# Plane 0 released on its own, VectorE's row work reordered, and normalised rows kept as three phase planes

## The edit

The normalised buffer xn holds, for each row, three contiguous planes (columns 0, 3, 6, ...; 1, 4, ...; 2, 5, ...) where it held the columns in their order. ScalarE writes them with two activations per image in place of one. TensorE's products into y plane 0 wait for the ReLU that reads plane 0 (a new semaphore, plane0_read), no longer for both ReLUs; VectorE's writes of y planes 1 and 2 wait for both. VectorE's step is cut into finer parts, with one order for steps with two chains and another for the rest. At the start there are six slots for statistics halves in place of four (two of them in chain 1's x buffer, whose first loads move to steps 6, 9 and 12), part of the statistics is worked out before the last image is in, and the first normalisation is shared out differently between ScalarE and VectorE. Stores are issued one step later in program order, and TensorE's warm-up products go from 5 to 3.

```diff
-        xn = per_chain(lambda n: sb(n, [C, NS, R, G * ROW]), "xn")
+        xn = per_chain(lambda n: sb(n, [C, NS, R, M, S]), "xn")
...
-            return xn[c][:, k % NS, r, ROW * lo:ROW * hi].rearrange("p (s m) -> p m s", m=M)
+            return xn[c][:, k % NS, r, :, K * lo:K * hi]
...
+        def image_planes(c, k, b):
+            rows = xr[c][:, k % XS, b, :].rearrange("p (r w) -> p r w", w=W)
+            at = K * b
+            return ((rows[:, :, 0:W:M], xn[c][:, k % NS, :, 0, at:at + U]),
+                    (rows[:, :, 1:W].rearrange("p r (k m) -> p r m k", m=M)[:, :, 0:2, :],
+                     xn[c][:, k % NS, :, 1:M, at:at + U - 1]))
...
+        FIRST_NORM = ((0, 2), (4, 6))
...
-                    pe.wait_ge(positive_ready[lane], step)
+                    pe.wait_ge(plane0_read[lane], step)
...
-                    rows, rows_n = image_rows(c, k, b)
-                    last = nc.scalar.activation(rows_n, rows, ACT.Identity,
-                                                scale=norm[c][:, g % 2, 0, b:b + 1],
-                                                bias=norm[c][:, g % 2, 1, b:b + 1])
-                if end == G or (c == 0 and k == 0):
+                    for rows, rows_n in image_planes(c, k, b):
+                        last = nc.scalar.activation(rows_n, rows, ACT.Identity,
+                                                    scale=norm[c][:, g % 2, 0, b:b + 1],
+                                                    bias=norm[c][:, g % 2, 1, b:b + 1])
+                if end == G:
                     last.then_inc(norm_ready[c], 1)
+                return last
...
-                                     by_image(y_ps[lane][:, 0, 0:S])[:, lo:hi, 0:U], ACT.Relu)
+                                     by_image(y_ps[lane][:, 0, 0:S])[:, lo:hi, 0:U],
+                                     ACT.Relu).then_inc(plane0_read[lane], 1)
...
+            FIRST_LOADS = (6, 9, 12)
             sp.wait_ge(weights_step, WEIGHT_STEPS)
-            load(1, 2)
-
+            for slot in range(SLOTS, FIRST_SLOTS):
+                sp.wait_ge(stat_taken[slot], uses[slot])
             for step in range(STEPS):
                 for c in CHAINS:
                     taken = taken_in(c, step)
@@ -315,14 +327,16 @@
                     if at and at[1] == AGGREGATE and at[0] + 2 < GROUPS:
                         for j in range(2):
                             load_half(c, at[0] + 2, j)
-                    n = step - LEAD * c
-                    if 0 <= n < ROWS:
-                        k, part = divmod(n, R)
-                        if part == R - 2 and k >= 1 and k - 1 + XS < ALL_CHUNKS:
-                            load(c, k - 1 + XS)
-                        if part == R - 1:
-                            store(c, k)
-
+                for c in CHAINS:
+                    k, part = divmod(step - LEAD * c, R)
+                    if part == 0 and 0 < k <= ALL_CHUNKS:
+                        store(c, k - 1)
+                    if part == R - 2 and 0 < k <= ALL_CHUNKS - XS:
+                        load(c, k - 1 + XS)
+                if step in FIRST_LOADS:
+                    load(1, FIRST_LOADS.index(step))
...
+            for first, end in FIRST_NORM:
+                normalise(0, 0, first, end).then_inc(first_norm_ready, 1)
...
+                if b == taken[-1]:
+                    channel_stats(0, 0, end=False)
...
-            def take_middle(lane, step):
+            def outer_outputs(lane, step):
                 _, _, lo, hi = work(lane, step)
                 one, minus = plus_one[lane][:, lo:hi, :], by_image(minus_ps[:, 0:S])[:, lo:hi, 0:U]
                 t1, t2 = part[lane][:, 0, lo:hi, :], part[lane][:, 1, lo:hi, :]
-                y_0, y_1, y_2 = (by_image(y_ps[lane][:, j, 0:S])[:, lo:hi, :] for j in range(M))
-                two = y_0[:, :, 0:U]
+                two, y_1, y_2 = (by_image(y_ps[lane][:, j, 0:S])[:, lo:hi, :] for j in range(M))
                 dve.wait_ge(one_taken[lane], step + 1)
                 dve.wait_ge(minus_done[lane], step + 1)
                 if step:
@@ -668,17 +685,25 @@
                 nc.vector.tensor_tensor(t1, one, minus, ALU.add).then_inc(part_ready[lane], 1)
                 nc.vector.tensor_tensor(t2, one, minus, ALU.subtract).then_inc(part_ready[lane], 1)
                 dve.wait_ge(part_ready[lane], 2 * step + 1)
+                if step:
+                    dve.wait_ge(positive_ready[lane], step)
                 nc.vector.scalar_tensor_tensor(y_1[:, :, 0:U - 1], two[:, :, 0:U - 1], 4.0, t1[:, :, 0:U - 1],
                                                ALU.mult, ALU.add)
                 nc.vector.tensor_tensor(y_2[:, :, 0:U - 1], t1[:, :, 1:U], two[:, :, 1:U],
                                         ALU.add).then_inc(y02_ready[lane], 1)
+
+            def inner_outputs(lane, step):
+                _, _, lo, hi = work(lane, step)
+                two = by_image(y_ps[lane][:, 0, 0:S])[:, lo:hi, 0:U]
                 dve.wait_ge(part_ready[lane], 2 * step + 2)
                 dve.wait_ge(y02_ready[lane], step + 1)
-                nc.vector.scalar_tensor_tensor(two, two, 2.0, t2, ALU.mult, ALU.add).then_inc(y1_ready[lane], 1)
+                nc.vector.scalar_tensor_tensor(two, two, 2.0, part[lane][:, 1, lo:hi, :], ALU.mult,
+                                               ALU.add).then_inc(y1_ready[lane], 1)
...
+            def last_difference(lane, step):
+                _, _, lo, hi = work(lane, step)
+                nc.vector.tensor_tensor(e[lane][:, 2, K * lo:K * hi], plane(lane, D[2], lo, hi),
+                                        plane(lane, D[4], lo, hi), ALU.subtract).then_inc(e2_ready[lane], 1)
+
             def end_streams(lane, step):
                 _, _, lo, hi = work(lane, step)
                 at = slice(K * lo, K * hi)
-                nc.vector.tensor_tensor(e[lane][:, 2, at], plane(lane, D[2], lo, hi), plane(lane, D[4], lo, hi),
-                                        ALU.subtract).then_inc(e2_ready[lane], 1)
                 dve.wait_ge(e2_ready[lane], step + 1)
                 nc.vector.scalar_tensor_tensor(ends[lane][:, :, at], e[lane][:, 0:2, at], 2.0, e[lane][:, 1:3, at],
                                                ALU.mult, ALU.subtract).then_inc(ends_ready[lane], 1)
...
-                take_middle(0, step)
-                for lane in LANES:
-                    end_streams(lane, step)
-                take_middle(1, step)
+                if LEAD <= step < ROWS:
+                    outer_outputs(0, step)
+                    last_difference(0, step)
+                    inner_outputs(0, step)
+                    last_difference(1, step)
+                    end_streams(0, step)
+                    end_streams(1, step)
+                    outer_outputs(1, step)
+                    inner_outputs(1, step)
+                else:
+                    last_difference(0, step)
+                    last_difference(1, step)
+                    end_streams(0, step)
+                    end_streams(1, step)
+                    outer_outputs(0, step)
+                    inner_outputs(0, step)
+                    outer_outputs(1, step)
+                    inner_outputs(1, step)
```

More of the change, by code:

```diff
@@ L31, in conv_scan_kernel @@
     PLANE = S + 2
-    ROW = M * K
     R = 3
@@ L45, in conv_scan_kernel @@
     PIECE = HALF // PIECES
-    SLOTS = 4
+    SLOTS, FIRST_SLOTS = 4, 6
     BN = 2 * PIECES * 6
@@ L156, in conv_scan_kernel @@
         x_stored = [[sem(f"x_stored{c}_{s}") for s in range(XS)] for c in CHAINS]
-        stat_loaded = [sem(f"stat_loaded{s}") for s in range(SLOTS)]
-        stat_taken = [sem(f"stat_taken{s}") for s in range(SLOTS)]
+        stat_loaded = [sem(f"stat_loaded{s}") for s in range(FIRST_SLOTS)]
+        stat_taken = [sem(f"stat_taken{s}") for s in range(FIRST_SLOTS)]
         sum_taken = sem("sum_taken")
@@ L177, in conv_scan_kernel @@
         ends_ready = per_lane(sem, "ends_ready")
+        plane0_read = per_lane(sem, "plane0_read")
         positive_ready = per_lane(sem, "positive_ready")
@@ L181, in conv_scan_kernel @@
         first_normalised = sem("first_normalised")
+        first_norm_ready = sem("first_norm_ready")
         base_taken = per_chain(sem, "base_taken")
@@ L219, in by_image, with half_in @@
             return a.rearrange("p (g k) -> p g k", k=K)
[L222 to L227, removed]
-        half_slot, half_use = {}, {}
-        uses = [0] * SLOTS
+        def image_planes(c, k, b):
[5 more added lines that the diff above has]
+        FIRST_NORM = ((0, 2), (4, 6))
+        half_slot, half_use = {}, {}
+        uses = [0] * FIRST_SLOTS
+        def half_in(slot):
+            if slot < SLOTS:
+                return stat_in[:, slot, :]
+            first = HALF * (slot - SLOTS)
+            return xr[1][:, 0:XS - 1, :, :].rearrange("p s g n -> p (s g n)")[:, first:first + HALF]
         def place_half(c, g, j, slot):
@@ L241, in conv_scan_kernel @@
```

(74 more changed lines are left out.)

## The computation

```python
def _gn(v, G=32, eps=1e-5):
    g = v.reshape(B_, G, C_ // G, H_, W_)
    ...
    return ((g - m) / jnp.sqrt(s + eps)).reshape(v.shape)

def step(carry, x_row):
    inp = x_row + carry
    out = jax.nn.relu(conv_row(inp) + bias[None, :, None])   # 9 taps along the row, 128 -> 128 channels
    return (out, out)

x = x + scan(step, 0, rows of _gn(x))
```

## Where the time went without the edit

| what | value |
|---|---|
| time, median of 3 runs | 2214.79 us (2211.91 to 2215.43) |
| profiled execution: time, span | 2214.41 us, 2212.7 us |
| TensorE busy | 2047.4 us, 93% |
| VectorE busy | 1972.9 us, 89% |
| ScalarE busy | 1324.6 us, 60% |
| GpSimd busy | 553.2 us, 25% |
| chain that ended last | PE 56%, DVE 24%, ACT 9%, issue 7%, DMA 2% |
| granted TensorE clock, mean | 0.986 |

### One profiled run, no edit

How to read it: one execution, slowest core, us unless ns; L and a number is a source line. 1 busy time by engine, 2 the same in 40 slices (tenths; PEclk the granted TensorE clock), 3 DMA queues, 4 the chain that set the end, 5 groups by cost and what they waited for, 6 DMA issues and landing times.

```text
span 2212.7 us, 30679 instructions
## 1 busy us (share of the span) xinstructions
PE 2047.4 (93%) x10070; PEld 1704.7 (77%) x10070; DVE 1972.9 (89%) x3860; ACT 1324.6 (60%) x2316; POOL 553.2 (25%) x341
## 2 busy tenths in 40 slices
PE   1888899999998999999998999999999999999998
PEld 0777777787776777777777777778777777778887
DVE  6877889999997999999998899999999999998997
ACT  5668876456767676446667766546766544443343
POOL 0121222222222222222222222222222222222222
PEclk7999999999999999999999999999999999999999
DMA  9745644444555555335545655433564342332321
GB/s 349 257 154 185 219 157 132 160 149 141 180 197 184 190 197 182 123 112 200 179 162 195 212 178 170 149 106 129 178 217 156 112 156 90 112 112 86 116 90 68
DMA packets 218557, 356.46 MB, mean 161 GB/s; under 512 B 5280, under 2 KB 201888, under 8 KB 218400
## 3 DMA queue, kind: packets, MB, share of 16 engines
q1 hardware_dynamic: 218400, 354.51, 46.6%
HBM read 236.52 MB, written 117.96 MB: 160 GB/s over the span
## 4 chain that ended last, share of the span: by engine, by line
PE 56%; DVE 24%; ACT 9%; issue 7%; DMA 2%; DVEq 1%; POOL 0%; ACTq 0%; SPq 0%; POOLq 0%
PE y_ps L361 29%; PE one_ps L361 14%; PE minus_ps L361 13%; DVE z L689 10%; ACT positive L493 5%; DMA stat_in<-in_x 2%; DVE ends L716 2%; DVE e L699 2%; ACT xn L467 2%; DVE part L668 1%; DVE z L701 1%; DVE y_ps L677 1%; DVE e L713 1%; DVE y_ps L671 1%; DVE y_ps L673 1%
## 5 line engine op out<-in xcount | busy, mean ns | idle before, releaser
L351 POOL TENSOR_TENSOR xr<-positive,xr 128x800 f32<-128x800 f32 (+1 forms) x334 | 551.8, 1652 | 1653.3 <-DVE middle L705 1241.9
L361 PE MATMUL y_ps<-ends,w 128*128 128x264 f32 (+1 forms) x4008 | 813.7, 358 | 19.2 <-DVE y_ps L673 11.7
L361 PEld LDWEIGHTS y_ps<-ends,w 128*128 128x128 f32 x4008 | 680.3, 190 | 131.4 <-issue 14.8
L361 PE MATMUL y_ps<-e,w 128*128 128x272 f32 (+1 forms) x2004 | 466.9, 369 | 90.6 <-ACT positive L493 87.5
L361 PEld LDWEIGHTS y_ps<-e,w 128*128 128x128 f32 x2004 | 336.7, 190 | 195.4 <-DVE e L699 115.2
L491 ACT ACTIVATE positive<-y_ps 128x272 f32<-128x272 f32 (+1 forms) x334 | 164.3, 492 | 528.4 <-DVE z L689 511.6
L689 DVE SCALAR_TENSOR_TENSOR z<-y_ps,xn 128x864 f32<-128x864 f32 (+1 forms) x326 | 378.9, 1162 | 87.3 <-PE y_ps L361 72.9
L361 PE MATMUL one_ps<-middle,w 128*128 128x272 f32 (+1 forms) x2004 | 453.6, 362 | 0.0
L361 PE MATMUL minus_ps<-middle,w 128*128 128x272 f32 (+1 forms) x2004 | 452.2, 361 | 0.0
L467 ACT ACTIVATE xn<-xr,norm 128x300 f32<-128x300 f32 x764 | 428.8, 623 | 1.4 <-DVE norm L655 1.4
L361 PEld LDWEIGHTS one_ps<-middle,w 128*128 128x128 f32 x2004 | 347.2, 190 | 58.7 <-DVE middle L705 0.5
(11 more groups left out here) (59 smaller groups left out, 692.0 us busy)
## 6 DMA issues: line engine op xcount, KB each, us to landing
stat_in<-in_x SPq DMA_DIRECT2D x128, 900.0 KB, 7.2
xr<-in_x SPq DMA_DIRECT2D x96, 1200.0 KB, 8.6
out<-xr SPq DMA_DIRECT2D x96, 1200.0 KB, 5.9
xr<-in_taps SPq DMA_DIRECT2D x1, 576.0 KB, 10.2
bias_col<-in_bias SPq DMA_DIRECT2D x1, 0.5 KB, 11.2
```

The costliest lines, as they stand in the source:

```text
L351: nc.gpsimd.tensor_tensor(x_row(c, n, lo, hi), positive[lane][:, lo:hi, :], x_row(c, n, lo, hi), ALU.add).then_inc(row_final[lane], 1)
L361: return nc.tensor.matmul(bank, weight, moving, start=start, stop=stop, skip_group_check=True)
```

## On the chip

Run time stayed within half a per cent, up by 0.27%.

The changed kernel is slightly slower: 2220.61 us (median of 8 runs, 2220.21 to 2222.22) against 2215.11 us (8 runs), a ratio of 1.0027 with a 95% interval of 1.0017 to 1.0037. The profiled execution took 2220.57 us, its span is 2218.8 us, the mean granted clock 0.984.

A forecast was written before the change was run, and what follows sets the result against it. TensorE was taken to pace two-chain steps and VectorE single-chain steps. Gains of 40 (two chains) + 0 (first single-chain stage) + 9 (last stage) + 1 (start), about 50 us, gave 2166 us, range 2140 to 2198 us.

The forecast's parts named there:

- early release: Two-chain stage: releasing TensorE's plane 0 products after the first ReLU closes a 0.30 us gap per step, some 40 us back.
- start: Opening: a shorter tail of the first statistics gives about 2 us, the opening normalisation takes half back; 1 us.
- ScalarE's price: Normalisation: two activations per image cost 0.3 us more each, 1.6 us a two-chain step and 0.9 us a single-chain step.
- way to the other side: Strided activations cost 0.5 us more per image, ScalarE fills the step, both ReLUs late, about 2235 us; slower given 0.08.
- Single-chain steps: Last stage, VectorE-paced: shorter sums and fewer exposed dependencies save about 0.4 us in each of 23 steps, 9 us.
- first single-chain stage: Chain 0 alone, where ScalarE also takes statistics: its added cost eats up the gain, 0 us.

## Looking back

### Why the prediction was wrong

The forecast was a kernel about 50 us faster, at 2166 us with a range from 2140 to 2198; it took 2220.6 us, 5.5 us more than before. The main cause: the normalised rows written as planes need two ScalarE activations per image in place of one, and this layout took back 47 of the 55 us that the early release of plane 0 gives. The kernel before with the release alone took 2159.8 us, and with release and planes, all else as before, 2206.7 us. The new orders of VectorE, the new start and the moved loads, which were not separated from each other, took the last 14 us.

| us gained, by stage | forecast | changed kernel | release alone | release and planes |
|---|---|---|---|---|
| start | 1 | 5.8 | -1.4 | -0.9 |
| chain 0 alone | 0 | -12.1 | 3.4 | -20.1 |
| two chains | 40 | 16.0 | 51.3 | 37.9 |
| chain 1 alone | 9 | -16.8 | 1.6 | -9.0 |

- The early release was forecast at 40 us, from the 0.30 us gap per two-chain step. The mechanism was right and the size too small: alone it gave 55 us. The wait before the plane 0 products fell by 35.5 us, and the six products behind the gap had also taken 1.61 us on the chain where others took 1.38.
- The step that failed is ScalarE's price. The forecast put two activations at 0.3 us more per image and gave that no term in the two-chain stage, because 1.6 us more per step seemed to fit into idle time. Three images went from 1.67 to 3.01 us, 0.45 us more each. And the average of idle time was the wrong measure, since what counts is which work comes late. With two chains the last images of a chunk are written just before VectorE reads them, so VectorE waited 0.94 us in every third step, and 40.9 us in all where it was 7.2. In the single-chain steps the other lane's ReLU and the copy that VectorE needs next queue behind the images: with release and planes TensorE stood 0.87 us and VectorE 0.96 us for them, in two of three steps. Of the 47 us, 13.4 lie with two chains and 34.1 in the single-chain stages. The changed kernel with one activation per image (its last column left out) took 2177.3 us, 43 us less. The Trainium skill ("ScalarE: Activation LUTs", section "What ACT_TABLE_LOAD costs") gives an activation as 186 ns plus 93 ns for each pointer operand plus 0.833 ns per element. By that the old one, with two pointers, is estimated at 622 ns, and the trace agrees with 624; for the new ones it gives 457 and 537 ns, and the trace has more, 516 and 659. In these figures an activation with two pointers costs 372 ns before its first element. Three activations of 624 ns took 1.67 us in the trace, so neighbours overlap by about 0.1 us, and splitting one in two is estimated to cost 0.27 us again; the rest of the 0.45 us goes with the new access pattern, for which one activation took 791 ns where the old one took 624.
- The way to the other side that the forecast named was strided activations at 0.5 us more per image, with ScalarE full, both ReLUs late, and 2235 us. Its price per image is close to the 0.45 us measured, and its time was 14 us too high. Its mechanism holds only in part. From 1000 to 1200 us ScalarE was busy for 172.4 us where it had been for 138.9, so it was not full. With two chains TensorE waited less for ReLUs than before (11.2 us for 53.4), and the rows came late instead. That the time lies so near is partly luck, since 17 us of the loss come from where GpSimd's sum runs, which the forecast did not name.
- Single-chain steps were forecast 0.4 us shorter in the last stage, from VectorE's shorter sums and fewer exposed dependencies, if ScalarE let them. They went from 8.03 to 8.84 us. The sum did get shorter (the 864-element one 1.06 us, as estimated at 1.1). ScalarE's late work is one reason. The other is what else runs while the reordered operations do, which the forecast left out: two end-stream operations of 0.82 us took 1.66 us beside GpSimd's sum. With GpSimd's sum moved behind them, in single-chain steps alone, the kernel took 2203.9 us and these steps 8.29 us. The traces show the stretch only where both operands lie in SBUF: operations with one operand in PSUM kept their 0.29 us beside GpSimd's sum. The Trainium skill ("SBUF — State Buffer", section "Who interferes with whom") says that a VectorE instruction with two SBUF inputs contends with a GpSimd instruction that reads SBUF. The traces agree: 0.82 against 1.66 us by GpSimd's place alone.
- The first single-chain stage was forecast even, with ScalarE's cost eating up the gain. It lost 12.1 us, after gains at chunk ends: the fifth step fell from 14.4 to 8.8 us, which with release and planes in the old order it did not (12.4 us). That fits the loads of chain 1 that moved out of the way of the statistics, for whose inputs ScalarE no longer waits; it was not tried alone.

With one activation per image and GpSimd moved, the changed kernel took 2145.4 us (again with the last column left out), so these two costs together hid 75 us.

### What to carry to other kernels

Judge work that is added to an engine with idle time by its last deadline, not by its mean share: here ScalarE was 60% busy, and 0.45 us more per image still cost 47 us in all together with the layout, since VectorE reads a chunk's last images as soon as they are written and the next ReLU queues behind them. Split a change that mixes a cheap gain with a layout: one semaphore gave 2.5%, and the layout beside it took 47 of these 55 us back. Before VectorE's operations are reordered, list which of them read two SBUF operands and what GpSimd does at that time.

### What the runs showed of the hardware

- The access pattern of an operand changes the time of an operation. 297 elements, read at every third f32 column and written in runs of 33, took ScalarE 791 ns, and 300 elements in order 624 ns. The 864-element sum of VectorE took 1328 ns with an operand read at every third column and 1057 ns with that operand in order. The plain copy of 864 elements out of the same buffer went the other way, from about 950 to 1050 ns (7 copies); no run explains that.
- A gap on TensorE cost more than its idle time: with 0.30 us of idle time per step closed, the steps became about 0.5 us shorter (14.15 to 13.65 us).
- VectorE's operation with two SBUF operands stretched beside GpSimd's sum (0.44 to 1.06 us in a two-chain step, two operations of 0.82 to 1.66 us in a single-chain step), while GpSimd's own sum grew only from 1.04 to 1.19 us.
